# A graph layer's segment sum: one stream of 128-node blocks against two streams of 64-node blocks on column halves of TensorE

### What is the reference?

```python
xn = layernorm(x)                                  # 8192 x 512
h = xn @ gnn_weight.T                              # 8192 x 512
gnn = segment_sum(edge_weight[:, None] * h[dst], src, 8192)   # 131072 edges, src random
mix = linear_attention_and_mlp(xn)                 # 8 heads of 64, 256 random features, hidden 1024
x = x + gnn + mix
z = layernorm(x)
return x + gelu(z @ tril(W1).T + b1) @ tril(W2).T + b2    # the layout of the products shortened
```

### What does the change do?

Blocks have 64 nodes, and there are 128 of them. The sorted tiles are laid out so that one stream of tiles goes through the blocks from the first upward and a second one from the last downward; a super is one tile of each stream. The tile of the first stream is multiplied into PSUM partitions 0 to 63 (64 stationary columns), that of the second into 64 to 127. The running sum has one stream in each half; the sync queue looks after every super at two flags and stores half blocks of 64 rows. The streams meet in a middle block, whose two parts are added at the end. The sort has 128 buckets: the rank works on 4 columns at a time (16 steps a chunk), with the diagonal of the triangle set to 32768, so that a maximum over the buckets finds the own one and the multiplication by the one-hot falls away. The running count comes from one scan instruction in place of nine doubling steps. GpSimd's scatters and gathers are written out, without loops, without staging copies and without the waits at the end of each chunk.

```diff
-BLOCKS = N // P
-SORT_COLS = 8
+LANES = 64
+BLOCKS = N // LANES
+SORT_COLS = 4
...
-RANK_Q, RANK_K, RANK_V, RANK_E = 0, 1, (2, 3, 4), (5, 6, 7)
+OWN, RANK_UNIT = 32768.0, 8.0
+RANK_Q, RANK_K, RANK_V = {1: 0, 3: 1}, {1: 2, 3: 3}, {0: 4, 1: 5, 2: 6, 3: 7}
+RANK_E = {(h, at): 8 + 2 * h + at for h in range(PAIRS) for at in range(2)}
...
@@ sync queue @@
+            def store_block(u, flagged, a):
+                row = (2 * BLOCKS - 1 - flagged) * LANES + N if u else flagged * LANES
+                sp.dma_start(agg_d[bass.ds(row, LANES), :], acc[u * LANES:(u + 1) * LANES, a, :])\
+                    .then_inc(agg_stored[u], 16)
+                hold(sp, agg_stored[u], flagged * 16)
...
-                        here = sp.value_load(block_of[0:1, bass.ds(s, 1)], min_val=0, max_val=BLOCKS - 1)
-                        nxt = sp.value_load(block_of[0:1, bass.ds(s + 1, 1)], min_val=0, max_val=BLOCKS)
-                        with sp.If(here < nxt):
-                            sp.dma_start(agg_d[bass.ds(here * P, P), :], acc[:, a, :]).then_inc(agg_stored, 16)
-                            hold(sp, agg_stored, (here + 1) * 16)
+                        up = sp.value_load(block_of[0:1, 0, bass.ds(s, 1)], min_val=0, max_val=2 * BLOCKS - 1)
+                        down = sp.value_load(block_of[0:1, 1, bass.ds(s, 1)], min_val=0, max_val=2 * BLOCKS - 1)
+                        with sp.If(up > BLOCKS - 1):
+                            store_block(0, up, a)
+                        with sp.If(down > BLOCKS - 1):
+                            store_block(1, down, a)
...
@@ GpSimd @@
-            with pool.Fori(0, CHUNKS) as i:
-                hold(pool, addr_made, i + 1)
-                g.tensor_copy(stage_rec[:, :, :], rec[:, bass.ds(i * CCOLS, CCOLS), :]).then_inc(staged, 1)
-                g.tensor_copy(stage_addr[:, :], addr[:, bass.ds(i * CCOLS, CCOLS)]).then_inc(staged, 1)
-                hold(pool, staged, 2 * i + 2)
-                for c in range(CCOLS):
-                    pool.indirect_dma_start(
-                        out=slots_d, out_offset=bass.IndirectOffsetOnAxis(ap=stage_addr[:, c:c + 1], axis=0),
-                        in_=stage_rec[:, c, :], in_offset=None).then_inc(scattered, 16)
-                hold(pool, scattered, (i + 1) * (16 * CCOLS))
+            for c in range(COLS):
+                if c % CCOLS == 0:
+                    hold(pool, addr_made, c // CCOLS + 1)
+                pool.indirect_dma_start(
+                    out=slots_d, out_offset=bass.IndirectOffsetOnAxis(ap=addr[:, c:c + 1], axis=0),
+                    in_=rec[:, c, :], in_offset=None).then_inc(scattered, 16)
...
-            with pool.Fori(0, CHUNKS - B1 - 1) as i:
-                gather(i, SEG)
-            gather(CHUNKS - B1 - 1, SEG_LAST)
+            for gr in range(TILES // GT):
+                hold(pool, seg_full, GSUP * gr + GSUP)
+                for t in range(GT):
+                    pool.indirect_dma_start(
+                        out=ring[:, gr % GS, t, :], out_offset=None, in_=h_d,
+                        in_offset=bass.IndirectOffsetOnAxis(ap=slots[:, gr * GT + t, 2:3].bitcast(I32), axis=0))\
+                        .then_inc(gathered[gr % GS], 16)
...
@@ VectorE: the count, the one-hots of the sort, the rank, the one-hots of the segment sum @@
-            k, d = 0, 1
-            while d < HALF:
-                vec.tensor_copy(runs[:, 1 - k, 0:d], runs[:, k, 0:d])
-                link(vec.tensor_tensor(runs[:, 1 - k, d:HALF], runs[:, k, d:HALF], runs[:, k, 0:HALF - d], ALU.add))
-                k, d = 1 - k, 2 * d
+            link(vec.tensor_tensor_scan(runs, counts, zeros, 0.0, ALU.add, ALU.add))
...
-                    bucket[:, bass.ds(i * CCOLS + r * SORT_COLS, SORT_COLS)].unsqueeze(2)
-                    .broadcast_to([P, SORT_COLS, BLOCKS]),
-                    block_ids[:, :].unsqueeze(1).broadcast_to([P, SORT_COLS, BLOCKS]), ALU.is_equal)\
+                    bucket[:, bass.ds(i * CCOLS + r * SORT_COLS, SORT_COLS)].unsqueeze(1)
+                    .broadcast_to([P, BLOCKS, SORT_COLS]), block_ids[:, :, :], ALU.is_equal)\
                     .then_inc(onehot_made, 1)
...
                 hold(dve, rank_full, i * SORT_STEPS + (r + 1))
-                settle()
-                vec.tensor_tensor(picked, ps[:, RANK_BANK, :].rearrange("p (c b) -> p c b", b=BLOCKS),
-                                  onehot[:, r % 2, :, :], ALU.mult).then_inc(rank_free, 1)
-                hold(dve, rank_free, i * SORT_STEPS + (r + 2))
-                ch.step(vec.tensor_reduce(pos[:, r * SORT_COLS:(r + 1) * SORT_COLS], picked, X, ALU.add))
+                vec.tensor_reduce(pos[:, r * SORT_COLS:(r + 1) * SORT_COLS],
+                                  ps[:, RANK_BANK, :].rearrange("p (b c) -> p c b", c=SORT_COLS), X, ALU.max)\
+                    .then_inc(rank_free, 1)
...
-                        oh[:, b * SUP + t, :, :], lane_ids[:, :].unsqueeze(1).broadcast_to([P, 2, P]),
-                        slots[:, bass.ds(c, 1), 0], w.unsqueeze(2).broadcast_to([P, 2, P]), ALU.is_equal, ALU.mult)
+                        oh[:, b * SUP + t, :, :], lane_ids[:, :].unsqueeze(1).broadcast_to([P, 2, LANES]),
+                        slots[:, bass.ds(c, 1), 0], w.unsqueeze(2).broadcast_to([P, 2, LANES]), ALU.is_equal, ALU.mult)
...
@@ TensorE: the segment products @@
-                mm3(ps[:, SEG0 + k % 2, :],
-                    [([oh[:, k % 2 * SUP + t, p, :] for p in range(2)],
-                      [ring[:, gr % GS, k % GSUP * SUP + t, p * D:(p + 1) * D] for p in range(2)])
-                     for t in range(SUP)]).then_inc(seg_full, 1)
+                for c, (p, q) in enumerate(PARTS):
+                    for u in range(SUP):
+                        ins = mm(ps[u * LANES:(u + 1) * LANES, SEG0 + k % 2, :], oh[:, k % 2 * SUP + u, p, :],
+                                 ring[:, gr % GS, k % GSUP * SUP + u, q * D:(q + 1) * D],
+                                 start=c == 0, stop=c == len(PARTS) - 1)
+                ins.then_inc(seg_full, 1)
```

More of the change, by code:

```diff
@@ L61 @@
 AR = 4
-SEG = -(-(E // SUP_EDGES + BLOCKS) // (CHUNKS - B1))
+TILES = E // P + BLOCKS
+SUPERS = TILES // SUP
+SEG = -(-SUPERS // (CHUNKS - B1))
 SEG += -SEG % AR
-SUPERS = E // SUP_EDGES + BLOCKS
 SEG_LAST = SUPERS - SEG * (CHUNKS - B1 - 1)
-TILES = SUPERS * SUP
 GROUPS = SEG * SUP // GT
@@ L168, in build @@
     rows = lambda a: a.rearrange("(c t p) d -> p c t d", p=P, t=NT)
-    x_v, xn_v, y_v, out_v, agg_v, h_v = rows(x), rows(xn_d), rows(y_d), rows(out), rows(agg_d), rows(h_d)
+    x_v, xn_v, y_v, out_v, agg_v, h_v = rows(x), rows(xn_d), rows(y_d), rows(out), rows(agg_d[N:2 * N, :]), rows(h_d)
+    first_v = first_d.rearrange("r (i b c) -> r i b c", b=BLOCKS, c=CCOLS)
     qT_v = qT_d.rearrange("p (c k) -> p c k", c=CHUNKS)
@@ L204, in build @@
         keep = sb("keep", [P, SUPERS])
-        block_of = sb("block_of", [1, SUPERS + 1], I32)
+        block_of = sb("block_of", [1, SUP, SUPERS], I32)
+        same = sb("same", [P, 1])
         pbd = sb("pbd", [P, 2, 2 * NF], F16)
@@ L241, in build @@
         bucket = lay(COLS, dt=F16)
-        onehot = lay(2, SORT_COLS, BLOCKS, dt=F16)
+        onehot = lay(2, BLOCKS, SORT_COLS, dt=F16)
         pos = lay(CCOLS); posi = lay(CCOLS, dt=I32); posl = lay(CCOLS, dt=I32); post = lay(CCOLS, dt=I32)
         at[0] = 0
-        runs = lay(2, HALF); firstT = lay(HALF, dt=I32); hi_i = lay(HALF, dt=I32)
+        runs = lay(COLS); first_i = lay(COLS, dt=I32)
         ARENA = 29728
@@ L258, in build @@
         hb = lay(2 * NT, D, dt=F16).rearrange("p (t h) n -> p t h n", h=2)
-        picked = lay(SORT_COLS, BLOCKS)
-        first = lay(2 * SORT_COLS * BLOCKS, dt=F16)
+        first = lay(BLOCKS, CCOLS // 4, dt=F16)
         at[0] = WEIGHTS_END
         raw = lay(JB * D + KB * HID + KB * D)
-        bv_raw = lay(D); bv_h = lay(D, dt=F16); fb_raw = lay(D); fb_h = bv_h
+        bias_raw = lay(D); bias_h = lay(D, dt=F16)
         srci = lay(COLS, dt=I32); ewf = lay(COLS); lanei = lay(COLS, dt=I32)
         ohb = lay(OHB, COLS, dt=F16)
[L267 to L273, removed]
+        spare = ohb.rearrange("p b c -> p (b c)")
+        hi_i = spare[:, 0:2 * COLS].bitcast(I32)
+        hl = spare[:, 2 * COLS:4 * COLS].rearrange("p (h c) -> p h c", h=2)
+        upto = lay(P)
+        tile_i = lay(SUP, SUPERS, dt=I32); passed = lay(SUP, SUPERS, dt=F16); blk_f = lay(SUP, SUPERS)
+        tile_f = tile_i.bitcast(F32); changed = tile_f
+        lane_i = lay(LANES, dt=I32); blkid_i = lay(BLOCKS, SORT_COLS, dt=I32); blkid_f = lay(BLOCKS); row_f = lay(2)
+        toti = lay(2, dt=I32); supn = lay(2); ends = lay(4)
         at[0] = 0
@@ L319, in build @@
          x_loaded, xn_made, xn_stored, z_ready, z_made, first_loaded, q_stored, h_stored, mm_full, tr_full, hi_made, lo_made,
-         tmp_made, max_made, exp_made, kv_full, kv_free, rank_full, rank_free, addr_made, staged, scattered, phase_done,
```

(138 more changed lines are left out.)

131 lines of the change are left out of this document (56 added, 75 removed).

### What did one profiled run look like?

One profiled execution on the slowest core, in us unless ns is written; L12 is line 12 of the kernel. 1 busy time (PEld: TensorE's weight loads), 2 busy tenths in 40 slices (PEclk: granted clock), 3 DMA queues, 4 the chain that ended last, 5 costly groups with the idle time before them and its releaser, 6 DMA issues.

```text
span 4309.3 us, 84242 instructions
## 1 busy us (share of the span) xinstructions
PE 3708.2 (86%) x21102; PEld 1932.5 (45%) x21102; DVE 2978.6 (69%) x6632; ACT 1654.3 (38%) x3050; POOL 2286.8 (53%) x2268
## 2 busy tenths in 40 slices
PE   4588888888888966999999999999999999998888
PEld 1244344434444442554454455455445445554444
DVE  6677777777777653776776676677677667666555
ACT  2355455455555541322322222232232322233665
POOL 3057777777776776555555555555555555541000
PEclk8799999999999988999999999999999999999999
DMA  3111111111111014555555555565555556554342
GB/s 125 62 51 51 50 50 41 51 60 50 41 51 60 21 54 135 173 171 177 169 173 169 172 183 154 173 184 168 178 169 175 174 173 182 162 134 155 127 158 106
DMA packets 224985, 529.31 MB, mean 123 GB/s; under 512 B 58980, under 2 KB 59108, under 8 KB 220136
## 3 DMA queue, kind: packets, MB, share of 16 engines
q0 software_dynamic: 124928, 303.70, 25.5%
q1 hardware_dynamic: 91240, 204.52, 13.2%
q10 hardware_dynamic: 8448, 16.78, 1.1%
HBM read 420.57 MB, written 104.27 MB: 122 GB/s over the span
## 4 chain that ended last, share of the span: by engine, by line
PE 38%; POOL 24%; issue 18%; DVE 11%; ACT 3%; DVEq 2%; DMA 2%; SPq 1%; POOLq 0%; ACTq 0%
PE ps L1491 30%; POOL slots_d L650 23%; DVE arena L1226 3%; PE ps L1737 3%; PE ps L1796 2%; DVEq L1226 1%; DMA slots_d<-stage_rec,stage_addr 1%; DVE arena L1237 1%; PE ps L1724 1%; DVEq L340 1%; DVE arena L1351 1%; ACT edge L855 1%; PE ps L1776 1%; ACT arena L712 1%; SPq L510 1%
## 5 line engine op out<-in xcount | busy, mean ns | idle before, releaser
L665 POOL DMA_INDIRECT arena<-h_d,stage_dst x1152 | 1201.5, 1043 | 956.4 <-PE ps L1491 688.9
L1491 PE MATMUL ps<-arena 128*128 128x512 f16 (+1 forms) x8832 | 1512.9, 324 | 72.3 <-DMA arena<-h_d,stage_dst 37.4
L650 POOL DMA_INDIRECT slots_d<-stage_rec,stage_addr x1024 | 1030.8, 1007 | 344.3 <-issue 331.3
L1491 PEld LDWEIGHTS ps<-arena 128*128 128x128 f16 x8832 | 674.4, 102 | 774.1 <-issue 124.5
L1237 DVE SCALAR_TENSOR_TENSOR arena<-arena,keep,ps 128x512 f32<-128x512 f32 x576 | 427.3, 742 | 274.0 <-PE ps L1491 182.2
L808 ACT ACTIVATE arena<-ps,nmax 128x256 f32<-128x256 f32 x512 | 214.9, 471 | 880.0 <-DVE nmax L1335 880.0
L1226 DVE SCALAR_TENSOR_TENSOR arena<-lane_ids,slots 128x256 f16<-128x256 f32 x1156 | 506.4, 479 | 0.2 <-DVE slots L1401 0.2
L1491 PE MATMUL ps<-pbd,arena 128*128 128x512 f16 x1536 | 405.3, 390 | 48.2 <-DVE arena L1166 38.5
L1491 PE MATMUL ps<-arena,w_s 128*128 128x512 f16 x1536 | 344.3, 382 | 21.4 <-DVE arena L1389 21.4
L1491 PE MATMUL ps<-w_s,arena 128*128 128x512 f16 x1536 | 341.5, 379 | 2.2 <-DVE arena L1389 2.2
L1737 PE MATMUL ps<-kv,arena 128*128 128x65 f32 x2048 | 266.8, 273 | 68.8 <-DVE arena L1328 67.7
(11 more groups left out here) (211 smaller groups left out, 4519.2 us busy)
## 6 DMA issues: line engine op xcount, KB each, us to landing
arena<-h_d,stage_dst POOLq DMA_INDIRECT x1152, 3.9
arena<-qT_d SPq DMA_DIRECT2D x17, 1024.0 KB
arena<-xn_d SPq DMA_DIRECT2D x17, 1024.0 KB, 7.4
arena<-in_x SPq DMA_DIRECT2D x16, 1024.0 KB
xn_d<-arena SPq DMA_DIRECT2D x16, 1024.0 KB, 4.4
qT_d<-arena SPq DMA_DIRECT2D x16, 1024.0 KB, 4.0
h_d<-arena SPq DMA_DIRECT2D x16, 1024.0 KB, 4.3
slots_d<-stage_rec,stage_addr POOLq DMA_INDIRECT x1024
```

Source lines behind the costliest of these rows:

```text
L650: pool.indirect_dma_start(out=slots_d, out_offset=bass.IndirectOffsetOnAxis(ap=stage_addr[:, c:c + 1], axis=0), in_=stage_rec[:, c, :], in ...
L665: pool.indirect_dma_start(out=ring[:, gr % GS, t, :], out_offset=None, in_=h_d, in_offset=bass.IndirectOffsetOnAxis(ap=stage_dst[:, c:c + ...
L1491: ins = mm(bank, lhs[p], rhs[q], start=start and c == 0, stop=c == n - 1)
```

### What were the times without the change?

| what | value |
|---|---|
| median of 3 runs | 4315.05 us (4308.17 to 4315.37) |
| profiled execution, its own time | 4311.07 us |
| span of its profile | 4309.3 us |
| busy in the span | TensorE 86%, VectorE 69%, GpSimd 53%, ScalarE 38% |
| granted TensorE clock, mean | 0.95 of full speed |
| addresses of the first and the last sort chunk made at | 241.8 and 1528.8 us |
| running sums added at | 1679.3 (first) to 3919.2 us (last) |
| 114 matmuls in a row on the chain of waits (2,420 us) | 24.79 us |
| sync queue in 2,000 to 3,000 us: waits for its block stores | 108.5 us in 31 waits |
| the same queue: waits for VectorE's running sum | 253.3 us in 110 waits |

### What did the forecast say?

The prediction took TensorE to set the segment stage's pace: 4,315 us, less 285 there, plus 75 for the longer sort, gave 4,105 us; it predicted 4,100 us, range 3,940 to 4,300.

### Faster or slower?

Change in run time: +3.6%.

The kernel became slower: 4471.09 us (median of 4, 4459.13 to 4473.01) against 4312.72 us, a ratio of 1.0363 with a 95% interval from 1.0345 to 1.038. The profiled execution took 4459.13 us, its span is 4457.4 us.

The account below looks back on a forecast made before the run.

Parts of the forecast that it names:

- The sort's charge: Sort, ahead of the segment stage: longer ranks, counting and scatters together delay the start of that stage by 75 us.
- the added steps: Sort, ranks from 8 to 16 a chunk: VectorE gains up to 5.5 us a chunk, TensorE 3.5 us.
- The count: Sort: counting twice as many buckets costs at least 35 us.
- Scatters without pauses: Sort: written-out scatters save the pauses between chunks, about 6 of 88 us, but follow a later-ending A phase.
- If the column halves run side by side: Segment stage: products in both column halves overlap, so up to 375 us go; 300 us counted.
- The rival of the prediction: Segment stage: halves run one after the other, products stay at 217 ns, sort's 75 us remain; about 4,370 us; slower 0.18.
- TensorE sets the pace of the segment stage: Segment stage, about 1,670 to 3,800 us: TensorE bounds it, its segment products cost 750 us; the change takes 285 us off.
- twice as many stores: Segment stage: the sync queue waits for twice as many block stores of 3.5 us; named beside the floor.
- 15 even chunks of 77 gathers: Segment stage: 77 gathers a chunk give a floor of 97 of 140 us; 121 us taken for each of 15 chunks.

### Why was the prediction wrong?

**The main cause of the slower kernel is the place of the 16 rank steps in the orders of TensorE and VectorE, more than their amount.** In the sort the change doubles the steps in which TensorE ranks edges into a single PSUM bank and VectorE reduces that bank. In the key-feature part of each chunk TensorE waited up to 2.9 us a head for a reduce that VectorE's order put late, and VectorE then waited 2.8 us for the product behind it. With VectorE's steps moved within its own order alone, and every instruction kept, a chunk of phase A took 90.7 us in place of 99.7 and the kernel 4326.98 us in place of 4471.09: 144 of the 158 us lost come back. What is left of phase A's loss (90.7 against 85.8 us a chunk) was not taken apart; by an estimate the eight added rank steps, which hold TensorE 0.64 us each from start to start, are 5.1 us, about that size.

**The sort's charge was mis-sized.** The prediction charged 75 us for all that the sort adds ahead of the segment stage; it was 221 us (first running sum at 1900.2, not 1679.3 us). The prediction priced the added steps by their own durations: up to 5.5 us of VectorE and 3.5 us of TensorE a chunk. VectorE's work rose by 1.3 us a chunk only, since the one-hot fell from 685 to 423 ns. The chunk grew by 13.9 us, of which TensorE's idle time ahead of rank matmuls makes 11.2 (16.4 against 5.2 us). A sum of durations has no place for a wait that two orders make. With VectorE's steps moved, the first running sum came at 1764.3 us: 85 us late, near the 75 charged, and the other 136 us are the price of the order. The count, priced at 35 us or more, took 40 (its last matmul started at 131.2, not 91.0 us), with the first chunk 49.

**Scatters without pauses gave 38 us.** The prediction counted on about 6 us a chunk that GpSimd no longer pauses. But the addresses came only every 99.7 us, and the scatters waited 429.7 us for them over the whole sort; the stretch from the last address to the first running sum shrank by 38 us, and more use of it the traces do not show.

**"If the column halves run side by side" held.** Six products of a super take 0.77 us in place of 1.29. The Trainium skill, on the page "TensorEngine Tiling (Array Packing)", section Key Properties, says that different tiles can load weights and multiply in parallel and that a change of the tiling mode drains the engine. The trace agrees with the first, and the second fits the four transposes behind a super, 0.59 us in place of 0.44, though no run here shows that a drain is their cause. The rival of the prediction, halves one after the other and 4,370 us, named the right side for a reason that the trace rules out.

**"TensorE sets the pace of the segment stage" is the step that failed.** It carried the 285 us that the prediction took off this stage; the stage got 81 us shorter. TensorE was busy 93% there, and GpSimd waited for it, but the share counted segment products that its order puts between the steps of the attention, and did not say what the stage waits for. With two of the three segment products left out of the kernel before, some 500 us of TensorE's time, the stage lost 50 us and TensorE's busy share fell to 80%; with the same cut in the kernel after the stage lost nothing (+23 us). In both the granted clock fell, from 0.99 to 0.91 and from 0.95 to 0.87, and the matmuls that stayed were busy 112 and 119 us longer, so these cuts do not say what TensorE's time is worth at an unchanged clock. The Trainium skill says, on the page "Perfetto Trace Analysis", section "Identifying the Most-Contended Engine", that the busy share of matmuls is not a good measure of how close TensorE is to its roofline, because pipelined instructions look smaller in the trace. The trap here is another one: 93% was busy, and a tenth of a cut came back.

**The forecast needed both steps.** With the stage's 81 us and the sort at the 75 charged, the kernel would by this sum have stayed as it was; with the 285 us forecast and the sort at 221, it would have been some 60 us faster. The two errors together make the loss.

**What sets the pace instead is shared, as far as the cuts show.** Without the sync queue's flags and stores the stage of the kernel after is 92 us shorter, that of the kernel before 50 us; so the part of the queue that came with the change, above all twice as many stores, which the prediction named and did not price, takes some 42 us, and with the queue's work left out of both kernels the change is worth 122 us in this stage (2066.9 against 2189.4). With the one-hots built only for the first two supers VectorE loses 350 us of work and the stage 108 us. The granted clock rose with these two cuts of the kernel after, from 0.95 to 0.98 and 0.97, so their figures hold what the clock gave. No single cut gave more, and the cuts were not combined: how the rest splits between VectorE's work, the queue and the waits of a step from engine to engine stays open. The prediction's 15 even chunks of 77 gathers were also not the kernel's: 14 have 40 supers (80 gathers), the last has 16.

### What carries over to other kernels?

A busy share near full can mean that an engine's gaps are filled, and not that it sets the pace; cut its filler work in a trial, see whether the stage follows, and look at the granted clock beside it, before pricing a change by it. Where two engines hand a single buffer back and forth, look at where each one's program order puts its turn: doubling the turns can cost more in waiting than in work, and moving one engine's turn can bring it back without touching an instruction. A queue that waits for each store can be part of the pace, and more so when the change doubles its stores.

### What did the runs show of the hardware?

Products into the two column halves, each 512 columns long, overlap: 1.29 to 0.77 us for two times three, a factor of 1.7, not 2. Behind such a group the first work on the full array is slower: four transposes took 0.59 in place of 0.44 us. And with less work on TensorE its granted clock was lower where the stage did not get much shorter: 0.91 in place of 0.99 in the kernel before with a third of the segment products, 0.87 in place of 0.95 in the kernel after. These are means over a stretch in which the clock changes between its two levels, 2.4 and 1.2 GHz; in the first of the two pairs TensorE's busy share had fallen from 93 to 80% in the same stretch, and the matmuls that stayed were busy 112 us longer.
